# A message-passing network on one core: relation banks freed one by one, sums a block later, last group steps placed by hand

**Profile.** The page is one execution under the profiler, slowest core; times in us unless marked ns, Lnnn a source line. Parts: engine busy times, 40 slices in busy tenths (PEclk is TensorE's granted clock), DMA queues, the critical chain, the costliest instruction groups (busy, mean ns, idle before and its releaser), DMA issues.

```text
span 2993.3 us, 29090 instructions
## 1 busy us (share of the span) xinstructions
PE 1465.2 (49%) x4582; PEld 636.2 (21%) x4583; DVE 2097.2 (70%) x3654; ACT 1204.0 (40%) x3238; POOL 1788.1 (60%) x1818
## 2 busy tenths in 40 slices
PE   2124555566544544344344444444334222679995
PEld 1101111121111111113111111111111001666552
DVE  6747777887766766676778888887677687343554
ACT  0013333343333344441556656665455553111221
POOL 3357777777777777741777777677777770030111
PEclk7556666566556566765555555555555555689885
DMA  5132222222222222220222222222222110074210
GB/s 138 50 76 58 58 58 61 57 61 54 60 58 61 62 62 63 62 45 22 55 61 58 58 68 58 58 57 57 57 58 54 31 30 6 1 270 167 86 36 5
DMA packets 124347, 186.67 MB, mean 62 GB/s; under 512 B 62045, under 2 KB 79154, under 8 KB 124127
## 3 DMA queue, kind: packets, MB, share of 16 engines
q0 software_dynamic: 57776, 89.59, 13.1%
q1 hardware_dynamic: 48894, 70.70, 7.5%
q10 hardware_dynamic: 17618, 25.71, 2.4%
HBM read 146.04 MB, written 39.84 MB: 62 GB/s over the span
## 4 chain that ended last, share of the span: by engine, by line
POOL 14%; PE 13%; DVE 11%; issue 11%; ACT 7%; DVEq 3%; DMA 2%; POOLq 1%; ACTq 0%; SPq 0%
POOL arena L551 14%; ACT arena L1201 4%; PE mm L689 4%; DVE red L1845 3%; PE mm L831 2%; PE hist L883 2%; PE l L953 2%; PE l L883 1%; PE tp L883 1%; DVE arena L2036 1%; PE tp L673 1%; DVE arena L1868 1%; DMA arena<-kv_tab,rec 1%; ACT T L1186 1%; ACT T L1187 1%
## 5 line engine op out<-in xcount | busy, mean ns | idle before, releaser
L551 POOL DMA_INDIRECT arena<-b_tab,lin x815 | 810.2, 994 | 352.2 <-issue 339.2
L551 POOL DMA_INDIRECT arena<-kv_tab,rec x815 | 808.6, 992 | 258.6 <-issue 238.7
L749 PE MATMUL l<-arena,identB 128*128 128x512 bf16 x996 | 404.1, 575 | 519.8 <-DVE arena L1736 510.5
L1201 ACT ACTIVATE arena<-arena,lin 128x64 f32<-128x64 f32 x1984 | 479.6, 333 | 0.0
L1845 DVE TENSOR_REDUCE red<-arena 128x128 f32<-128x2048 f32 x189 | 459.6, 2486 | 13.6 <-issue 12.8
L831 PE MATMUL mm<-Wslots,eaT 48*128 48x512 f32 x248 | 234.2, 1097 | 391.9 <-ACT eaT L1195 389.9
L1736 DVE TENSOR_SCALAR arena<-arena,digit 128x512 bf16<-128x512 int16 x744 | 257.6, 414 | 57.0 <-PE l L749 43.0
L771 PE MATMUL hist<-arena,oh_lo 125*128 125x225 bf16 x400 | 170.6, 583 | 246.8 <-DVE arena L1707 246.8
L749 PEld LDWEIGHTS l<-arena,identB 128*128 128x128 bf16 x996 | 116.7, 129 | 796.0 <-DVE arena L1736 615.3
L1198 ACT ACTIVATE arena<-arena 128x1024 f32<-128x1024 f32 x62 | 65.5, 1057 | 441.6 <-DVE arena L1868 441.6
L554 POOL DMA_INDIRECT out<-arena,infoR x25 | 24.7, 989 | 299.1 <-DVEq L2044 239.2
(11 more groups left out here) (385 smaller groups left out, 2545.6 us busy)
## 6 DMA issues: line engine op xcount, KB each, us to landing
arena<-at_tab SPq DMA_DIRECT2D x50, 800.0 KB, 4.5
at_tab<-T ACTq DMA_DIRECT2D x25, 800.0 KB, 3.4
arena<-kv_tab,rec POOLq DMA_INDIRECT x815, 2.5
arena<-b_tab,lin POOLq DMA_INDIRECT x815, 2.4
at_pack<-arena SPq DMA_DIRECT2D x25, 256.0 KB
T<-at_pack SPq DMA_DIRECT2D x25, 256.0 KB, 2.7
lin_tab<-lin ACTq DMA_DIRECT2D x62, 64.0 KB, 1.6
lin<-lin_tab SPq DMA_DIRECT2D x62, 56.0 KB
```

The lines of the kernel that those rows point to most:

```text
L551: return pool.indirect_dma_start(dst, None, table, offs(ap=index, axis=0))
L749: last = pe.matmul(l3[:, 0, :], identB[:], hot[:, j], start=False, stop=True, skip_group_check=True)
L1201: last = act.activation(dst[:, s], hh[u][:, s, 0:C], ACT.Identity, bias=bias[:, s:s + 1])
```

**Starting point.**

| | us |
|---|---|
| median of 3 runs (lowest to highest) | 2996.64 (2996.12 to 2997.23) |
| the profiled execution | 2994.94 |
| its span, first to last instruction | 2993.3 |
| PE busy | 1465.2 (49%) |
| DVE busy | 2097.2 (70%) |
| ACT busy | 1204.0 (40%) |
| POOL busy | 1788.1 (60%) |

**Reference program.**

```python
# third layer: z = h + segment_sum(h[src], dst), then an MLP, twice
h = relu(gin_conv(x, W1a, W1b)); h = relu(gin_conv(h, W2a, W2b))
x = layernorm(x + (h @ Wlin + blin))
# fourth layer: only its last set of weights reaches the output (18 relations)
T = einsum('ne,reo->rno', x, weights[2])
hidden = segment_sum(T[rel, idx] + bias[rel], idx) / max(cnt, 1)
out = layernorm(x + hidden)
```

**Patch.** The three banks of a block's relations get a count each. PE issues them in the order 2, 0, 1, raises `l3_full` after each, and waits before each only for the reader of that bank. DVE waits for banks 0 and 1 one at a time and raises `l3_used` after each.

On DVE, relation_sum is split into relation_terms(b) (the two multiplications) and relation_sum(b). A step does the terms of block b and then the sum of block b - 1. With that, finish of a group also moves to one step later, behind the terms of the next block; on ACT its square root stands after the scaling of the block that follows the group.

The loops end with step 24. What came in steps 25 to 32 (the MLP of group 6, the second half of that of group 5, and blocks 17 to 24 of the relations) is written out by hand on PE, ACT and DVE, in an order of its own; second_a of group 6 now stands before second_lin of group 5 in the ring of `mm` banks, which shifts the counts that third_x waits for.

```diff
@@ -358,7 +358,6 @@
         MM_MLP = [2 + 2 * len(GROUPS) + 3 * len(PAIRS), 2 + 4 * len(GROUPS) + 3 * len(PAIRS)]
         NG = len(GROUPS)
         LAG = 8
-        SLOTS3 = NB + LAG
         tmin_small = at(26575, EP, 5, dt=I16)
         dst_next = at(26585, EP, 1, dt=I32)
         descents = at(26586, EP, 2)
@@ -946,13 +945,14 @@
             def relations(b):
                 if b % 4 == 0:
                     pe.wait_ge(tp_evac, hTs[b // 4])
-                if b:
-                    pe.wait_ge(l3_used, b)
-                    pe.wait_ge(l3_usedA, b)
-                for j in range(3):
-                    last = pe.matmul(rel_banks[j][:, 0:6 * C], T1[0:C + 1, cols(b)],
-                                     Wrel[:, 6 * j:6 * j + 6].rearrange("k r n -> k (r n)"), start=True, stop=True)
-                last.then_inc(l3_full, 1)
+                for j in (2, 0, 1):
+                    if b and j == 2:
+                        pe.wait_ge(l3_usedA, b)
+                    if b and j < 2:
+                        pe.wait_ge(l3_used, 2 * b - 1 + j)
+                    pe.matmul(rel_banks[j][:, 0:6 * C], T1[0:C + 1, cols(b)],
+                              Wrel[:, 6 * j:6 * j + 6].rearrange("k r n -> k (r n)"), start=True, stop=True).then_inc(
+                        l3_full, 1)
 
             def layers(conv):
 
@@ -996,8 +996,8 @@
                     if conv:
                         pe.wait_ge(parts_ready, gi + 2)
                     head(GROUPS[gi][0], GROUPS[gi][-1] + 1)
-                for s in range(SLOTS3):
-                    tail = conv and 0 < s < NB
+                for s in range(NB):
+                    tail = conv and s > 0
                     if tail:
                         if s == 1:
                             pe.wait_ge(tp_evac, TP_H1)
@@ -1019,6 +1019,21 @@
                             third_x(gi)
                     if s >= LAG:
                         relations(s - LAG)
+                second_z(NG - 1)
+                second_b(NG - 2)
+                relations(17)
+                second_a(NG - 1)
+                second_lin(NG - 2)
+                relations(18)
+                relations(19)
+                third_x(NG - 2)
+                second_b(NG - 1)
+                relations(20)
+                second_lin(NG - 1)
+                relations(21)
+                third_x(NG - 1)
+                for b in range(22, NB):
+                    relations(b)
 
             pe.wait_ge(x_done, X2)
             big = pe.value_load(totI[0:1, 2:3], min_val=0, max_val=1)
@@ -1266,7 +1281,18 @@
                 ring["tp"] += 1
 
             act.wait_ge(counts_ready, 1)
-            for s in range(SLOTS3):
+
+            def scale_terms(b):
+                act.wait_ge(l3_full, 3 * b + 1)
+                if b >= 2:
+                    act.wait_ge(prod_summed, b - 1)
+                for k in range(6):
+                    r = 12 + k
+                    last = act.activation(prodL3[b % 2][:, r * C:(r + 1) * C], rel_banks[2][:, k * C:(k + 1) * C],
+                                          ACT.Copy, scale=cntR[:, b].rearrange("p a r -> p (a r)")[:, r:r + 1])
+                last.then_inc(l3_usedA, 1)
+
+            for s in range(NB):
                 for gi, g in enumerate(GROUPS):
                     if s == g[-1] + 3:
                         std(g[0], g[-1] + 1)
@@ -1281,16 +1307,27 @@
                         copy_single(T1[0:C, g[0] * P:(g[-1] + 1) * P], P * n, C)
                 b = s - LAG
                 if b >= 0:
-                    act.wait_ge(l3_full, b + 1)
-                    if b >= 2:
-                        act.wait_ge(prod_summed, b - 1)
-                    for k in range(6):
-                        r = 12 + k
-                        last = act.activation(prodL3[b % 2][:, r * C:(r + 1) * C], rel_banks[2][:, k * C:(k + 1) * C],
-                                              ACT.Copy, scale=cntR[:, b].rearrange("p a r -> p (a r)")[:, r:r + 1])
-                    last.then_inc(l3_usedA, 1)
-                    if b in [g[-1] for g in GROUPS]:
-                        std(b // 4 * 4, b + 1)
+                    scale_terms(b)
+                    if b - 1 in [g[-1] for g in GROUPS]:
+                        std((b - 1) // 4 * 4, b)
+            copy_single(ring2(0, NG - 1, 1), P, P)
+            relu(NG - 2, MM_MLP[1] + 3 * NG - 5, ring2(2, NG - 2, 4), 4 * P, 3)
+            scale_terms(17)
+            relu(NG - 1, MM_MLP[1] + 3 * NG - 4, ring2(1, NG - 1, 1), P, 2)
+            scale_terms(18)
+            std(20, 24)
+            scale_terms(19)
+            copy_single(T1[0:C, 20 * P:24 * P], 4 * P, C)
+            relu(NG - 1, MM_MLP[1] + 3 * NG - 2, ring2(2, NG - 1, 1), P, 3)
+            scale_terms(20)
+            std(24, 25)
+            std(16, 20)
+            scale_terms(21)
+            copy_single(T1[0:C, 24 * P:25 * P], P, C)
+            for b in range(22, NB):
+                scale_terms(b)
+            std(20, 24)
+            std(24, 25)
 
 
         @block.vector
@@ -2016,7 +2053,9 @@
 
             def third_x(gi):
                 g = GROUPS[gi]
-                s, n, k = slice(g[0], g[-1] + 1), len(g), MM_MLP[1] + 3 * gi + 2
+                s, n, k = slice(g[0], g[-1] + 1), len(g), MM_MLP[1] + 3 * gi + 2 + (gi == NG - 2)
+                if gi == NG - 2:
+                    dve.wait_ge(mm_evac, k)
                 dve.wait_ge(mm_full, k + 1)
                 tt(sR[:, s], xN[:, s], mm[:, k % 2, 0:C * n].rearrange("p (b c) -> p b c", c=C), ALU.add).then_inc(
                     mm_evac, 1)
@@ -2024,13 +2063,16 @@
                 layernorm(x1R, sR, g[0], g[-1] + 1, scr3)
                 d().then_inc(x_done, 1)
 
+            def relation_terms(b):
+                if b >= 2:
+                    dve.wait_ge(prod_summed, b - 1)
+                for j in range(2):
+                    dve.wait_ge(l3_full, 3 * b + 2 + j)
+                    tt(prodL3[b % 2][:, 6 * C * j:6 * C * (j + 1)].rearrange("p (r c) -> p r c", c=C),
+                       rel_banks[j][:, 0:6 * C].rearrange("p (r c) -> p r c", c=C),
+                       bc(cnts[:, b, 6 * j:6 * j + 6], C), ALU.mult).then_inc(l3_used, 1)
+
             def relation_sum(b):
-                dve.wait_ge(l3_full, b + 1)
-                for j in range(2):
-                    last = tt(prodL3[b % 2][:, 6 * C * j:6 * C * (j + 1)].rearrange("p (r c) -> p r c", c=C),
-                              rel_banks[j][:, 0:6 * C].rearrange("p (r c) -> p r c", c=C),
-                              bc(cnts[:, b, 6 * j:6 * j + 6], C), ALU.mult)
-                last.then_inc(l3_used, 1)
                 d()
                 dve.wait_ge(l3_usedA, b + 1)
                 red_(sumL3[:, b], prodL3[b % 2].rearrange("p (r c) -> p c r", c=C), X_AXIS, ALU.add).then_inc(
@@ -2067,8 +2109,8 @@
                     dve.wait_ge(tp_evac, TP_H1)
                     sum_loop(LOOP3, G3, acc3, 2 * C)
                 count_all()
-                for s in range(SLOTS3):
-                    if conv and s < NB:
+                for s in range(NB):
+                    if conv:
                         conv_sum(1, s, acc3, 2 * C)
                     for gi, g in enumerate(GROUPS):
                         if s == g[-1]:
@@ -2080,9 +2122,24 @@
                             third_x(gi)
                     b = s - LAG
                     if b >= 0:
-                        relation_sum(b)
-                        if b in [g[-1] for g in GROUPS]:
-                            finish(b // 4 * 4, b + 1)
+                        relation_terms(b)
+                    if b >= 1:
+                        relation_sum(b - 1)
+                        if b - 1 in [g[-1] for g in GROUPS]:
+                            finish((b - 1) // 4 * 4, b)
+                for b in range(NB - LAG, NB):
+                    if b == 18:
+                        third_x(NG - 2)
+                    relation_terms(b)
+                    if b == 20:
+                        third_x(NG - 1)
+                    relation_sum(b - 1)
+                    if b == 20:
+                        finish(16, 20)
+                    if b == 24:
+                        finish(20, 24)
+                relation_sum(NB - 1)
+                finish(NB - 1, NB)
 
             cnts = cntR.rearrange("p b a r -> p b (a r)")
             big = dve.value_load(totI[0:1, 2:3], min_val=0, max_val=1)
```

**Estimate beforehand.** Bounds: PE with its idle gaps in steps 8 to 24, and an engine-to-engine chain behind step 24. Gains of 14.6 + 11.1 = 25.7 us off the 2996.6 us median gave 2971 us, range 2954 to 2985.

**Effect.** The kernel now needs 0.71% less time.

The changed kernel takes 2975.67 us in the median of 4 runs (2968.97 to 2981.90), beside 2996.93 for the kernel before in the same session: a ratio of 0.9929, 95% interval 0.9907 to 0.9951. The forecast was 2971 us, in a range of 2954 to 2985. A second set of 5 runs gave 2977.3 and a ratio of 0.9911 (0.9895 to 0.9928). The profiled execution took 2981.9, the longest of the four, and its span 2980.2.

A forecast was written before the change was run, and what follows sets the result against it.

The forecast's parts named there:

- The four waits for ACT's copy: PE ahead of second_a in steps 12, 16, 20, 24: waits of 3.0 to 3.5 us behind finish's square root go.
- three came back at second_lin: PE just ahead of second_lin, three times: a new wait of 1.8 us for ACT's ReLU of second_b.
- The steps: Steps 8 to 24, first relations to second_a of group 5: a gain of 14.6 us together.
- The three periods: From one second_lin's end to the next in steps 8 to 24: 32.0, then 35.3 us; gains 4.2, 4.6, 2.6.
- the last stretch: From the last of these second_lin to second_a of step 24: 22.8 us, a gain of 3.2.
- the clock: PE's clock in steps 8 to 24: one fall costing 3.3 us a period, none ahead of the first period's second_lin.
- The budget of 30.2 us a period: PE's work at full clock in four steps: convolutions 16.3, relations 8.2, second_a and second_b 1.7, second_lin 2.8, transposes 1.2.
- The rivals of no fall: First rival, clock stays up: no falls behind second_lin, faster end, 2954 to 2958 us; chance 0.17.
- two falls a period: Second rival, stall only moves: the wait at second_lin keeps both falls, 2981, up to 2988 us; chance 0.19.
- The relations of the third row: Argument against the first rival: relations behind the third later second_lin take 2.57 us for five of six matmuls, full rate 2.1 to 2.2.
- The end: From second_a of group 5 to the span's end: 73.5 us for 84.6, gain 11.1; blocks 22 to 24 at 4.2 each.
- The sum: Whole kernel: gains 14.6 + 11.1 = 25.7 us off 2994.9 gives 2969.2; median 2996.6 - 25.7 = 2971; chance 0.58.

The follow-up runs named there:

- ACT's order alone: Kernel before with second_z's copy and second_a's ReLU ahead of finish's square root on ACT in steps 12, 16, 20, 24: 2971.1 us, ratio 0.9893.
- sums alone: Kernel before with only the sums a block later, finish and its square root a step later: 3000.8 us, ratio 0.9990.
- Banks alone: Kernel before with only the relations' banks counted and freed one by one: 2996.8 us, ratio 0.9977.
- banks and sums: Changed kernel without the part written out by hand (banks one by one, sums a block later, order of the loops): 2987.7 us, ratio 0.9957.

**Why the prediction was right.**

**The waits.** The four waits for ACT's copy went as forecast, three came back at second_lin, at most 1.64 us for 1.8, one is left at block 24 with 3.2 for 3.0, and relations(22) stall behind L1291 behind L1164. Each of these was read off the order of ACT's list and the durations around it. ACT's order alone shows that this was the right reading, and sums alone that moving finish by itself only moves the wait.

**The steps.** 13.5 us for 14.6. The three periods took 33.3, 35.1 and 35.7 us (forecast 32.0, 35.3 and 35.3), the last stretch 22.4 (22.8). The waiting came out right; the clock was under-sized. I took no fall behind the first second_lin and 3.3 us behind each of the others, 9.9 in all. Relations and convolution behind the four second_lin took 7.8, 9.2, 10.4 and 9.5 us (in the kernel before 6.1, 9.5, 7.8 and 9.5), which against 6.05 is 12.6. The budget of 30.2 us a period, added up in part from durations that overlap, was too long by about as much as the clock was too short: in the kernel with ACT's order alone the one period without gap or fall took 29.5 (2777.12 to 2806.61). That the two errors cancel is luck. The rivals of no fall and of two falls a period are both out: in this profile there was one in each, in the second profile none behind the first second_lin and one behind each of the others. The relations of the third row take 3.21 us with all six matmuls, not 2.57; the argument there is the same.

**The clock.** With ACT's order alone no pause is left ahead of second_a or second_lin; the falls behind second_a go, and those behind second_lin stay (9.48 us for 6.05). Without the bias matmuls these go too. So it is behind the stretch of small matmuls that the clock falls; a pause ahead of it isn't needed. The Trainium skill, "TensorE: Matmul & The Clock Gate", section "A second HAM failure mode: psum-queue depth-cycling", puts falls of the clock in a kernel of its own down to short, frequent pauses between groups of matmuls. The pauses ahead of falls here are single ones of 1.6 to 3.5 us (3.03 us ahead of 2790.96 in the kernel before), and behind second_lin there are falls with no pause in the profile; PE waited for no bank in steps 8 to 24 of the changed kernel, so the case of that rule, falls through the banks' waits, did not arise.

**The end.** 73.1 us for 73.5, with 4.37 and then 4.2 a block for 4.2. Banks alone, sums and both together give the parts: banks 6.5 off, sums 6.7 on; the two together leave it where it was, and the order by hand takes some 11.5 off.

**The sum.** The step that was off is the last one, "2994.9, so 2969.2; the median lies 1.7 above that execution". It takes the 2759.1 us ahead of the change as fixed. They aren't: 2759.1 to 2771.0 in nine profiles. The changed stretch was 0.7 us longer than forecast, both times, so the other 4.0 of the 4.7 us between 2971 and 2975.7 are put down to what precedes it, though only profiled executions show that part. The first profiles of the two kernels drift apart in several places; one is between the two gather loops, where PE's clock rose in one execution and not in the other over nearly the same work (windows of before, then of after):

```profile
1390.00:1410.00 20.00, 10.05 (x43) 6.79 (x44) 13.20 (x11) 6.66 (x27) 1.62 (x2) 0.67 0.14 33
```

```profile
1391.60:1411.60 20.00, 11.70 (x39) 10.09 (x39) 13.71 (x11) 6.38 (x26) 0.00 (x0) 0.50 0.11 27
```

Among it are the same 26 matmuls, which took 3.2 us of the 11.9 (before, then after):

```profile
1395.88 5.46 PE L689 MATMUL mm<-Wabm,T 65*128 65x192 f32 x26 [0.63 <-ACT T L1042]
```

```profile
1397.98 8.69 PE L688 MATMUL mm<-Wabm,T 65*128 65x192 f32 x26 [0.63 <-ACT T L1057]
```

What sets the clock there from execution to execution was not tried and stays open.

**What to carry to other kernels.**

An engine's list is a queue: when a step is late, look at what stands ahead of it in its own list and what that waits for. Here two edits that put a copy ahead of a square root were worth at least as much (28.0 us of the changed stretch) as freeing banks, delaying sums and ordering the end together (25.0). And moving a wait is not removing it: check what stands behind its new place.

A gain of under one per cent of the span is read from the stretch that the change touches: here the rest of the execution varied by 12 us, 0.4%, with nothing changed in it.

**What was not expected of the hardware.**

Eight small matmuls a group instead of sixteen kept the clock at 1.00 through 98 us, where with sixteen it fell to about half in most periods. In the nine profiles with sixteen, relations and convolution took at least 1.7 us longer than at full rate behind 32 of the 36 second_lin in steps 8 to 24; in the two profiles with eight, behind none of eight. A run of eight pairs cost not only its own 2.79 us: the work behind it took 1.7 to 3.4 us more where PE had not waited ahead of it, and up to 4.5 behind a wait of 1.6 (banks and sums). The four that were followed by full rate are each the first second_lin of these steps; why they were spared stays open.
